# Holding back the last expert loads, identity products on TensorE before the first gather lands, and an overflow list made in pieces

**Profiler page.** The page is one execution under the profiler, slowest core; times in us unless marked ns, Lnnn a source line. Parts: engine busy times, 40 slices in busy tenths (PEclk is TensorE's granted clock), DMA queues, the critical chain, the costliest instruction groups (busy, mean ns, idle before and its releaser), DMA issues.

```text
span 286.7 us, 5728 instructions
## 1 busy us (share of the span) xinstructions
PE 224.7 (78%) x1900; PEld 212.4 (74%) x1900; DVE 189.7 (66%) x590; ACT 128.9 (45%) x250; POOL 138.3 (48%) x182
## 2 busy tenths in 40 slices
PE   3638988999843044397999999999999999992290
PEld 1638767999743033297999999999999999992290
DVE  4558799999898999539352426567666655552580
ACT  3635686787722000032223255666667566650030
POOL 1293700476760023736666667767766676332000
PEclk9999999999985555589999999999999999999588
DMA  7823890941116999311241111111111112001948
GB/s 238 216 60 96 226 247 25 382 170 42 40 38 205 421 280 408 123 31 39 85 104 50 50 49 50 59 51 52 50 50 51 50 56 55 29 21 46 288 136 235
DMA packets 21830, 35.15 MB, mean 123 GB/s; under 512 B 6624, under 2 KB 14601, under 8 KB 21450
## 3 DMA queue, kind: packets, MB, share of 16 engines
q1 hardware_dynamic: 18482, 27.04, 30.6%
q0 software_dynamic: 3072, 6.69, 8.0%
q10 hardware_dynamic: 248, 1.07, 1.0%
HBM read 26.00 MB, written 8.79 MB: 121 GB/s over the span
## 4 chain that ended last, share of the span: by engine, by line
PE 62%; DVE 22%; DMA 7%; issue 4%; ACT 2%; POOL 1%; SPq 1%; POOLq 0%; DVEq 0%; ACTq 0%
PE ps L1003 15%; PE ps L1009 15%; PE ps L1024 15%; PE ps L1055 3%; DVE region_a L1167 3%; DMA projb<-in_proj_b_dram 3%; DVE region_a L1320 2%; PE ps L904 2%; PE ps L989 2%; DMA xg<-x2tab_dram,idx 2%; DMA wall<-yk_dram 2%; DVE region_a L1183 1%; PE ps L809 1%; PE ps L790 1%; DVE xslo L1152 1%
## 5 line engine op out<-in xcount | busy, mean ns | idle before, releaser
L569 POOL DMA_INDIRECT yk_dram<-yg,to x48 | 48.2, 1004 | 38.2 <-DVE yg L1441 36.3
L1426 DVE TENSOR_TENSOR hT<-sil,ps 128x512 f32<-128x512 f32 x48 | 33.0, 687 | 43.8 <-ACT sil L719 23.4
L563 POOL DMA_INDIRECT xg<-x2tab_dram,idx x48 | 47.1, 981 | 18.7 <-issue 14.3
L712 ACT ACTIVATE xTb<-ps 128x128 f32<-128x128 f32 x48 | 13.3, 277 | 69.1 <-PE ps L989 69.1
L726 ACT ACTIVATE w_up<-wall 128x1024 f32 x32 | 33.9, 1059 | 12.9 <-issue 12.9
L1003 PE MATMUL ps<-xTb,w_up 128*128 128x128 f32 x256 | 33.9, 275 | 0.0
L1024 PE MATMUL ps<-w_down,hT 128*128 128x128 f32 x256 | 33.9, 275 | 0.0
L1009 PE MATMUL ps<-xTb,w_up 128*128 128x128 f32 x256 | 33.8, 275 | 0.0
L719 ACT ACTIVATE sil<-ps 128x512 f32<-128x512 f32 x48 | 28.1, 585 | 11.7 <-PE ps L1003 11.7
L1024 PEld LDWEIGHTS ps<-w_down,hT 128*128 128x128 f32 x256 | 31.2, 192 | 0.2 <-issue 0.2
L1009 PEld LDWEIGHTS ps<-xTb,w_up 128*128 128x128 f32 x256 | 31.2, 192 | 0.0
(11 more groups left out here) (213 smaller groups left out, 456.7 us busy)
## 6 DMA issues: line engine op xcount, KB each, us to landing
wall<-in_wexp_dram SPq DMA_DIRECT2D x16, 768.0 KB, 9.1
wall<-yk_dram SPq DMA_DIRECT2D x4, 672.0 KB, 7.9
yk_dram<-blank SPq DMA_DIRECT2D x8, 280.0 KB
out_dram<-region_b SPq DMA_DIRECT2D x8, 256.0 KB, 3.4
ids_wide<-in_ids_dram SPq DMA_DIRECT2D x1, 1792.0 KB, 13.0
wv<-in_wv_dram ACTq DMA_DIRECT2D x1, 1024.0 KB, 7.4
region_b<-in_pick_dram SPq DMA_DIRECT2D x1, 896.0 KB, 8.3
xg<-x2tab_dram,idx POOLq DMA_INDIRECT x48, 2.6
```

What stands on the lines that cost most here:

```text
L563: pool.indirect_dma_start(xg[:, b % NG8, :], None, x2tab, bass.IndirectOffsetOnAxis(idx[:, b:b + 1], 0))\
L569: pool.indirect_dma_start(yk_dram, bass.IndirectOffsetOnAxis(to[:, b:b + 1], 0), yg[:, b % 4, :], None)\
L1426: dve.tensor_tensor(hT[:, b % 2, :], sil[:, b % 2, :], ps[:, 2 + b % 2, :], ALU.mult).then_inc(s["gate_done"], 1)
```

**Timings so far.**

| | before |
|---|---|
| time, median of 3 | 288.36 us |
| the profiled execution: time, span | 288.5 us, 286.7 us |
| PE busy | 224.7 us (78%) |
| DVE, ACT, POOL busy | 189.7, 128.9, 138.3 us |
| gathers `xg<-x2tab_dram,idx`, x48: median from issue to landing | 2.6 us |
| expert loads `wall<-in_wexp_dram`, x16, 768 KB each: the same | 9.1 us |

**Reference program.**

```python
tw = _routing_weights(xf, Wr, br, Wgate, bgate)     # two groups of four, two experts in each
out = jnp.zeros_like(xf)
for e in range(E):                                  # E = 16, D = 128, H = 512
    h = jax.nn.silu(xf @ W1[e]) * (xf @ W3[e])
    out = out + tw[:, e:e + 1] * (h @ W2[e])
```

**Modification.** The loads of experts 11-15 wait in addition for `xg_in[1]`, the landing of the second gather. TensorE does 12 products of the identity with itself into a PSUM bank that nobody reads, between the first list and the first transpose. The three VectorE products of the overflow list come one each behind blocks 1, 2 and 3, and the 48 TensorE products twelve each ahead of `back(4)` to `back(7)`; the list is saved behind block 8. The semaphores of the expert loads are shared by two experts each, and one unread tile is no longer cleared.

```diff
+WARM = 12
+OVER_FROM, OVER_PARTS = 4, 4
...
-        w_in = [sem(f"w_in{e}") for e in range(E)]
+        w_in = [sem(f"w_in{e}") for e in range(0, E, 2)]
...
-                    sp.dma_start(wall[:, e, :], d["wexp"][e]).then_inc(w_in[e], 16)
+                    sp.dma_start(wall[:, e, :], d["wexp"][e]).then_inc(w_in[e // 2], 16)
...
             sp.wait_ge(s["h2_in"], 16 * (B + 1))
+            sp.wait_ge(xg_in[1], 16)
             load_experts(FREE_LATE, E)
...
-            pool.memset(zero[:, :], 0.0).then_inc(s["zero_set"], 1)
...
             pe.wait_ge(s["ident_set"], 1)
+            for i in range(WARM):
+                mm(ps[:, 0, 0:SL], ident, ident, start=True, stop=True)
...
-                    pe.wait_ge(w_in[b], 16)
+                    pe.wait_ge(w_in[b // 2], 32)
...
-            def over_lists():
+            def over_lists(part):
                 pe.wait_ge(s["over_ready"], 1)
                 pe.wait_ge(s["idx_ready"], 1)
-                for i in range(NT * K):
+                n = NT * K // OVER_PARTS
+                for i in range(part * n, (part + 1) * n):
                     last = mm(ps[:, 7, 64:64 + 2 * NO], slot_rows[:, i, :], slot_over[:, i, :], start=i == 0, stop=i == NT * K - 1)
-                last.then_inc(s["list2_done"], 1)
+                if part == OVER_PARTS - 1:
+                    last.then_inc(s["list2_done"], 1)
...
-                if b == 4:
-                    over_lists()
+                if OVER_FROM <= b < OVER_FROM + OVER_PARTS:
+                    over_lists(b - OVER_FROM)
                 back(b)
...
-            def over_rows():
+            def over_rows(part):
...
-                link(dve.tensor_tensor(match, ... ALU.is_equal))
-                link(dve.tensor_tensor(slot_over[:, :, 0:NO], match, ... ALU.mult))
-                dve.tensor_tensor(match, match, ... ALU.mult).then_inc(s["over_ready"], 1)
+                if part == 0:
+                    link(dve.tensor_tensor(match, ... ALU.is_equal))
+                elif part == 1:
+                    link(dve.tensor_tensor(slot_over[:, :, 0:NO], match, ... ALU.mult))
+                else:
+                    dve.tensor_tensor(match, match, ... ALU.mult).then_inc(s["over_ready"], 1)
...
-                if b == 1:
-                    over_rows()
+                if 1 <= b < 4:
+                    over_rows(b - 1)
...
-                if b == 6:
+                if b == OVER_FROM + OVER_PARTS:
                     save_list(64, NO, "list2_done", "idx2_ready", empty2, E)
```

More of the change, by code:

```diff
@@ L230, in build @@
         mv1 = sb("mv1", [RT, NT, 2])
-        zero = sb("zero", [128, 1])
         minus_half = sb("minus_half", [RT, NT])
@@ L351, in build @@
         names = """ids_in early_in spans_in sel_in proj_in projb_in emb_in wqkv_in bqk_in wv_in wo_in bv_in bo_in
-        lam_in router_in rbias_in pick_in idswide_in kd_in table_clear zero_set ones_set half_set
+        lam_in router_in rbias_in pick_in idswide_in kd_in table_clear ones_set half_set
         var1_ready eps_set dft_ready std1_ready mv2_ready centred attended_ready var2_ready rstd2_ready
@@ L736, in _ @@
                     act.wait_ge(s["expert_ready"], 1)
-                    for e in range(E):
-                        act.wait_ge(w_in[e], 16)
+                    for arrived in w_in:
+                        act.wait_ge(arrived, 32)
                 if E <= b + 2 < NB:
@@ L1354, in over_codes @@
                 link(dve.scalar_tensor_tensor(out=code[:, :], in0=code[:, :], scalar=1.0, in1=kd[:, KD_J:KD_J + NO], op0=ALU.add, op1=ALU.add))
-            def over_rows():
+            def over_rows(part):
                 n = B * K * TB
                 match = slot_over[:, :, NO:2 * NO]
[L1360 to L1365, removed]
+                if part == 0:
+                    link(dve.tensor_tensor(match, batch_of[:, :, :].rearrange("p b i -> p (b i)").unsqueeze(2).to_broadcast([RT, n, NO]),
+                                           code[0:RT, :].unsqueeze(1).to_broadcast([RT, n, NO]), ALU.is_equal))
+                elif part == 1:
+                    link(dve.tensor_tensor(slot_over[:, :, 0:NO], match,
+                                           kd[0:RT, KD_TOK:KD_TOK + n].unsqueeze(2).to_broadcast([RT, n, NO]), ALU.mult))
+                else:
+                    dve.tensor_tensor(match, match, kd[0:RT, KD_K:KD_K + n].unsqueeze(2).to_broadcast([RT, n, NO]), ALU.mult)\
+                       .then_inc(s["over_ready"], 1)
             def over_experts():
@@ L1465, in _ @@
                     dve.wait_ge(s["expert_ready"], 1)
-                    for e in range(E):
-                        dve.wait_ge(w_in[e], 16)
+                    for arrived in w_in:
+                        dve.wait_ge(arrived, 32)
                 if E <= b + 2 < NB:
                     copy_down(b + 2)
-                if b == 1:
-                    over_rows()
+                if 1 <= b < 4:
+                    over_rows(b - 1)
                 if b == 0:
                     over_experts()
-                if b == 6:
+                if b == OVER_FROM + OVER_PARTS:
                     save_list(64, NO, "list2_done", "idx2_ready", empty2, E)
```

**Estimate beforehand.** The prediction took the first list and first gather, then TensorE alone at about 2.8 us a block, as the bound. Gains of 1.2 + 2.0 + 1.7 = 4.9 us, half a microsecond kept back, gave 283.9 us, range 281.0 to 288.0.

**Effect.** New time over old: 0.9856, so faster.

| | before | after |
|---|---|---|
| time, median | 289.18 us (4 runs, 287.32 to 290.31) | 284.69 us (4 runs, 283.34 to 286.63) |
| ratio, 95% interval | | 0.9856 [0.9815, 0.9898] |
| the profiled execution: time, span | 288.5 us, 286.7 us | 286.63 us, 284.7 us |
| end of the first list | 113.39 us | 116.11 us |
| from there to the end of the span | 173.3 us | 168.6 us |

What follows compares the result with a forecast made beforehand.

Steps and rivals of the forecast that it cites:

- The clock: First expert block: with the clock risen by then, the stretch from 120.58 shrinks from 5.7 to 3.7 us, gaining 2.0 us.
- The gather: Ahead of the first block: holding the loads shortens the first gather, so the block's matmuls start 1.2 us earlier.
- The late loads: Early blocks: held loads delay gathers 2 to 7, third transpose waits until about 128, kernel some 292 us; slower given 0.07.
- The list in pieces: Early blocks: three VectorE list products, one a block, fit gating's 1.9 us slack, removing TensorE's idle time of 1.7 us.

**Why the time came out near the prediction, and where its sum was wrong.**

**The measured outcome.** 284.69 us against a predicted 283.9 (281.0 to 288.0), ratio 0.9856 [0.9815, 0.9898]; a second set of runs gave 286.04 us, 0.9888 [0.9845, 0.9931]. The main cause is TensorE's clock at the start of the expert blocks, with the list in pieces second. With the identity products the granted clock was 1.00 at the first block, and the stretch from its first matmul to its down product took 3.7 us in all four executions with them; without them and without held loads it took 5.7, 5.9 and 6.3 us at a clock that began at 0.50. The pieces alone gave 287.27 us, 0.9977 [0.9938, 1.0015]. The pieces and the products, with the loads left where they had been, gave 284.97 us, 0.9852 [0.977, 0.9934]: as much as the whole change, and the two intervals do not meet. In the traces of these two kernels the time from the end of the first list to the first down product fell from 11.9 to 9.6 us.

**The clock, predicted as 2.0 us: right.** The prediction had twelve products of the identity with itself run while TensorE waited for the first gather, so that the clock would be up when the first block began. The gain is 2.0 to 2.6 us by the stretches just named. The Trainium skill, page "TensorE: Matmul & The Clock Gate", Part 1, says of it that "the default state is throttled, and activity releases the throttle"; the trace agrees, the granted clock going from 0.50 to 1.00 while nothing but the identity products ran on TensorE. What the products are worth beside the held loads is less sure: with the loads held and no products the clock happened to rise inside the first block, the stretch took 4.9 us, and the time was 285.75 us, 0.987 [0.9782, 0.9958]. Whether the held loads, by an earlier start, bring the clock up earlier or whether that execution was lucky, one trace can't tell.

**The gather, predicted as 1.2 us from holding the loads: the step that failed.** The prediction took the first gather's 4.93 us in the trace of before as the price of the loads, against a median of 2.6 us, and gave what the identity products left of the difference to the wait. That the loads hold this gather up is right: with them held it took 2.75 to 2.87 us in four executions, and with them not held it landed about 0.2 us behind the last of them in all four. (The prediction read the queues as full until about 116 us; the last load landed at 118.87.) The size is wrong. Three other executions with the loads not held showed 3.50, 3.56 and 4.14 us for that gather, and in them the first block began 5.5 to 5.9 us behind the list, not 7.0. Above all, with the products in place the gather lands as they end: with the wait alone taken away TensorE idled 0.19 us for it, and the first block moved by 0.3 us, not by 1.2. The trace of before against the trace of after shows 1.4 us here, close to the term, but most of that is the one long gather of that execution, and no work of the wait.

**The late loads, the strongest way to the other side: real, but costing TensorE little.** The prediction feared that the held loads would keep the third block waiting for its gather until about 128 us, and the kernel take 292 us. Its mechanism came about: in all four executions with held loads the gathers 4 to 8, issued while those loads ran, took 4.97 to 6.17 us, against 2.44 to 2.60 without. But only the fourth, issued as they were issued, made TensorE wait. In two of the three executions with both the wait and the products it took 6.16 and 6.17 us, and TensorE waited 1.0 and 0.9 us for it; in the third it took 4.97 us and came in time. The gathers behind it had a longer lead, as they are issued 1.25 us apart and TensorE takes one each 2.8 us, and the lead swallowed the rest. The Trainium skill, page "DMA: Bandwidth & Descriptors", section "Queues, rings and completion order", says that a DMA engine alternates between the queues it has work for, packet by packet; gathers that land late but long before the loads end (the fourth at 125.7 to 126.4 us, the last load at 133.4 to 134.7) fit that, though no run here shows the order of packets. So beside the products the wait saves 0.2 to 0.3 us ahead of the first block, or a little more, and gives 0.9 to 1.0 back in some executions; its net worth lies near zero, which the times with and without it (284.97 against 284.69 and 286.04 us) agree with but are too wide to settle.

**The list in pieces, predicted as 1.7 us: right in mechanism, somewhat large.** Block work from the first to the last down product took 131.5 us with pieces and 132.7 without, where no gather was late: 1.2 us. The missing half microsecond is seen in the trace: TensorE waits 0.3 us for the third VectorE product, and its 48 small products, split in four, take 0.52 and three times 0.35 us, 1.57 in all against 1.40 in one piece. With the list in one piece again the idle time of 1.7 us returned and the kernel took 286.81 us, 0.9925 [0.9888, 0.9962]. In that trace the late fourth gather cost 1.0 us besides, and the interval overlaps with that of the second set of runs of the whole change, so the size of this gain rests on the traces. The pieces alone came to 287.27 us, 0.9977 [0.9938, 1.0015]: a gain of 1.2 us in the trace that the times, spread over 3 us, show no more than as possible.

**That the sum fits** (4.9 predicted, 4.7 from the end of the list on in the two traces) is in part chance: the gather's term is not the wait's, and the trace of before had a long gather in it. Against the kernel with none of the three parts, whose gather was shorter, the time from the end of the list to the last down product fell from 144.2 to 140.8 and, in the second trace of the change, to 141.6 us: 3.4 and 2.6 us, which is the clock and the pieces less the late gather.

**What stays open.** How much the held loads are worth without the products, and whether the rest of the change, two experts to a semaphore and one tile not cleared, has a part in the first list's end, which lies from 113.4 to 116.1 us in eight executions. The one trace of before has the earliest; the seven others all have that rest, and in them the list ended at 114.7 us or later. The kernel with none of the three parts had its list end at 114.84 us and took the time of before, 0.998 [0.9942, 1.0018], so the rest of the change is not shown to cost anything; but each kernel has only one or two traces.

**What to carry to other kernels.**

Where a stage of matmuls opens at a granted clock of 0.50 behind a wait, products that nobody reads, put into that wait, can have the clock up before the stage begins: here twelve of them, hidden behind a gather, took 2.0 to 2.6 us off the stretch behind it. Before a wait is priced from one trace, see whether another trace of the same code has the same duration, and ask what would end next: a gather that landed 1.4 us sooner brought 0.2 to 0.3 us here, as TensorE was busy with something else. A transfer that is moved out of the way of one DMA meets the next one, so count the lead of those that follow. And ahead of a trace's first clock record take the clock from the durations of the matmul records, as the next section shows.

**What was not expected of the hardware.**

Early in the kernel the same 16 matmul records took 2.02 us in the trace of before and 3.75 us in the trace of after, and near that in all six other executions (3.69 to 3.75 us). The chain of before and the chain of after:

```profile
26.26 2.02 PE ps L809 x16
```

```profile
26.51 3.75 PE ps L810 x16
```

The window of 28 to 30 us in both, before and after:

```profile
28.00:30.00 2.00, 2.00 (x21) 2.00 (x20) 1.70 (x11) 0.46 (x1) 0.00 (x0) 1.00 0.86 226
```

```profile
28.00:30.00 2.00, 2.00 (x11) 2.00 (x11) 1.96 (x12) 0.00 (x0) 0.00 (x0) 1.00 0.86 218
```

Both show a granted clock of 1.00, yet 21 and 11 matmul records: the second goes at half the rate with TensorE busy throughout. The 1.00 is no reading here. The clock records kept with the traces begin with a rise to 1.00, at 25.63 us in the trace of before and at 31.68 us in that of after; ahead of its first record a trace says nothing of the clock, and the views print 1.00. The durations say what it was: in every trace the records become twice as fast where this first rise stands. In the kernel with none of the three parts it stands at 29.54 us, and the chain there is

```profile
26.02 3.70 PE ps L809 x16
29.72 0.31 PE ps L816 x4
30.03 1.82 PE ps L809 x16
```

So the first sixteen records ran at the low rate, 3.70 us, and the same sixteen operations a moment later at the high one, 1.82 us. The eight executions put in the order of this rise are also in the order of the first list's end:

| kernel | first rise of the clock, us | end of the first list, us |
|---|---|---|
| before | 25.63 | 113.39 |
| held loads and identity products, list in one piece | 29.41 | 114.71 |
| none of the three parts | 29.54 | 114.84 |
| the change, second trace | 30.41 | 115.39 |
| held loads and pieces, no products | 31.05 | 115.56 |
| products and pieces, loads not held | 31.14 | 115.82 |
| pieces alone | 31.48 | 115.99 |
| the change, first trace | 31.68 | 116.11 |

The sixteen records account for 1.7 of the 2.7 us by which the list of after ended later than that of before; that the clock accounts for the rest too is suggested by this order, not shown. What made the clock rise early in the one trace of before, chance or the code that all the others share, no run shows.
